# Two expert numbers packed into one value, read by TensorE one step ahead of the up products

## The diff under test

VectorE clips the expert numbers in float, and one more operation packs those of a pair, p = 8 * second + first. TensorE reads the packed value with one `value_load` and takes the numbers apart by a mask and a shift on registers. The reading for pair i + 1 stands right behind the up products of pair i.

```diff
-    owner_i = sb("owner_i", [P, ROUTED], I32)
+    owners = sb("owners", [P, ROUTED // BT], I32)
...
-            dve.tensor_scalar(owner_i[:], owner[:], float(EXPERTS - 1), None, ALU.min).then_inc(route, 1)
+            dve.tensor_scalar(owner[:], owner[:], float(EXPERTS - 1), None, ALU.min).then_inc(route, 1)
+            link(25)
+            pairs = owner[:].rearrange("p (j t) -> p j t", t=BT)
+            dve.scalar_tensor_tensor(owners[:], pairs[:, :, 1], float(EXPERTS), pairs[:, :, 0], ALU.mult, ALU.add)\
+                .then_inc(route, 1)
...
-                act.wait_ge(route, LINKS + 2)
+                act.wait_ge(route, LINKS + 3)
...
-        def up(i):
+        def owners_of(i):
+            j = i - SHARED2
+            if j < 0:
+                return [slice(EX - 1, EX)] * BT
+            if j == 0:
+                pe.wait_ge(route, LINKS + 2)
+            both = pe.value_load(owners[0:1, j:j + 1], min_val=0, max_val=EXPERTS * EXPERTS - 1)
+            return [bass.ds(both & (EXPERTS - 1), 1), bass.ds(both >> 3, 1)]
+
+        def up(i, chosen_by):
             wait(pe, h_done, i - 1)
...
-            if j == 0:
-                pe.wait_ge(route, LINKS + 1)
             if j >= 0:
                 pe.wait_ge(gx_low, j + 1)
-            if j < 0:
-                chosen_by = [slice(EX - 1, EX)] * BT
-            else:
-                chosen_by = [bass.ds(pe.value_load(owner_i[0:1, i:i + 1], min_val=0, max_val=EXPERTS - 1), 1)
-                             for i in range(2 * j, 2 * j + BT)]
...
         def experts():
-            expert = {}
+            expert = {0: owners_of(0)}
             product(CUT - 1, len(ORDER) - 4)
             for i in range(PARTS2 + 2):
                 if i < PARTS2:
-                    expert[i] = up(i)
+                    up(i, expert[i])
+                if i + 1 < PARTS2:
+                    expert[i + 1] = owners_of(i + 1)
                 if i == 1:
                     turn_sums(CUT - 1)
```

More of the change, by code:

```diff
@@ L2341, in up @@
             last.then_inc(up_done, 1)
-            return chosen_by
         def turn_hidden(i):
```

## The computation

```python
scores = sigmoid(xf @ gate_w.T)
_, sel = top_k(scores + expert_bias, 2)              # xf: 2048 tokens x 256
order = argsort(sel.reshape(-1), stable=True)        # the 4096 routed rows, sorted by expert
rin = xf[order // 2] * top_scores.reshape(-1)[order][:, None]
for e in range(8):
    m = (sel.reshape(-1)[order] == e)[:, None]
    h = silu(rin @ w1[e].T) * (rin @ w3[e].T)        # the up products, hidden width 128
    out_sorted = out_sorted + m * (h @ w2[e].T)      # the down products
routed = zeros.at[order // 2].add(out_sorted)
shared = silu(xf @ sw1.T) * (xf @ sw3.T) @ sw2.T
```

## Baseline

| | us |
|---|---|
| median of 3 runs | 1042.82 |
| lowest, highest | 1042.74, 1044.21 |
| the profiled execution | 1045.13 |
| its span | 1043.4 |
| TensorE (PE) busy in the span | 983.9 (94%) |
| VectorE (DVE) busy | 684.3 (66%) |
| ScalarE (ACT) busy | 563.2 (54%) |
| GpSimd (POOL) busy | 401.4 (38%) |

### One profiled run, no edit

How to read it: one execution, slowest core, us unless ns; L and a number is a source line. 1 busy time by engine, 2 the same in 40 slices (tenths; PEclk the granted TensorE clock), 3 DMA queues, 4 the chain that set the end, 5 groups by cost and what they waited for, 6 DMA issues and landing times. The chain is left out here.

```text
span 1043.4 us, 22955 instructions
## 1 busy us (share of the span) xinstructions
PE 983.9 (94%) x7996; PEld 823.7 (79%) x7996; DVE 684.3 (66%) x1605; ACT 563.2 (54%) x1328; POOL 401.4 (38%) x407
## 2 busy tenths in 40 slices
PE   4999999999999999999999999988799799999897
PEld 3888888888888888888888888877666698876665
DVE  6866566656664665665655666788777555548877
ACT  7545455545554544554544554457568645555553
POOL 6425233323332432432432523674346600035652
PEclk9999999999999999999999999999989999979989
DMA  5500100100100100100010000020202245432220
GB/s 212 215 1 1 52 1 2 50 0 0 50 0 0 50 0 0 50 0 0 0 50 0 0 1 1 2 82 2 67 16 77 85 128 162 142 112 72 86 87 21
DMA packets 29036, 49.05 MB, mean 47 GB/s; under 512 B 3293, under 2 KB 23773, under 8 KB 28893
## 3 DMA queue, kind: packets, MB, share of 16 engines
q1 hardware_dynamic: 25899, 39.81, 11.4%
q0 software_dynamic: 3072, 8.39, 2.5%
HBM read 34.43 MB, written 18.87 MB: 51 GB/s over the span
## 5 line engine op out<-in xcount | busy, mean ns | idle before, releaser
L494 POOL TENSOR_TENSOR gated_lo<-gated,gated_hi 128x512 fp32r<-128x512 f32 x63 | 81.7, 1297 | 344.8 <-ACT gated_hi L629 344.8
L725 DVE SCALAR_TENSOR_TENSOR gated<-th,two 128x512 f32<-128x512 f32 x64 | 44.0, 688 | 121.1 <-ACT sq L634 116.8
L742 DVE TENSOR_TENSOR acc<-bank,acc 128x512 f32<-128x512 f32 x128 | 88.0, 689 | 44.4 <-PE bank L1103 42.6
L951 PE MATMUL bank<-xn_hi,w_hi 128*128 128x512 f32 x254 | 107.5, 423 | 1.0 <-ACT q L584 1.0
L705 DVE TENSOR_TENSOR aw<-two,decay 128x256 f32<-128x256 f32 x256 | 106.1, 414 | 1.0 <-PE two L1023 1.0
L951 PE MATMUL bank<-xn_lo,w_hi 128*128 128x512 f32 x254 | 100.7, 397 | 0.0
L951 PE MATMUL bank<-xn_hi,w_lo 128*128 128x512 f32 x254 | 100.5, 396 | 0.0
L1042 PE MATMUL two<-aw,v 128*64 128x256 f32 (+1 forms) x1024 | 97.3, 332 | 0.0
L712 DVE TENSOR_TENSOR q_lo<-q,q_hi 128x512 fp32r<-128x512 f32 x64 | 51.0, 798 | 67.7 <-ACT q_hi L588 67.7
L1042 PEld LDWEIGHTS two<-aw,v 128*64 128x64 f32 x1024 | 63.5, 137 | 27.0 <-DVE aw L706 0.2
L502 POOL TENSOR_TENSOR ssq<-ssq,sq 128x512 f32<-128x512 f32 x64 | 83.8, 1309 | 0.0
(11 more groups left out here) (287 smaller groups left out, 2894.6 us busy)
## 6 DMA issues: line engine op xcount, KB each, us to landing
w_stage<-in_w SPq DMA_DIRECT2D x16, 640.5 KB, 5.0
parts<-xs SPq DMA_DIRECT2D x28, 256.0 KB, 2.2
wqkv<-rows SPq DMA_DIRECT2D x20, 256.0 KB, 2.9
raw<-in_w SPq DMA_DIRECT2D x4, 768.0 KB, 5.1
x<-in_x SPq DMA_DIRECT2D x4, 512.0 KB, 6.0
yg<-parts SPq DMA_DIRECT2D x8, 256.0 KB, 2.8
out<-xo SPq DMA_DIRECT2D x7, 256.0 KB, 2.2
wqkv<-in_wqkv SPq DMA_DIRECT2D x1, 776.0 KB, 9.4
```

What stands on the lines that cost most here:

```text
L494: pool.tensor_tensor(gated_lo[:, s % 2, :], gated[:], gated_hi[:, s % 2, :].bitcast(F32), ALU.subtract).then_inc(gated_split, 1)
L742: dve.tensor_tensor(part, out[:], part, ALU.add).then_inc(acc_done, 1)
L951: last = pe.matmul(out, a[:, i, c, cols], b[:, c, toks], start=(c == 0 and a is w_hi and b is xn_hi), stop=(c == CH - 1 and a is w_lo))
```

## Measured

The kernel now needs 0.9% less time.

| | before | after |
|---|---|---|
| median of 17 runs, us | 1041.42 | 1033.32 |
| lowest, highest, us | 1037.78, 1052.63 | 1028.13, 1039.21 |
| span of the profiled execution, us | 1043.4 | 1031.1 |

The ratio is 0.991, with a 95% interval of 0.989 to 0.993: 9.4 us faster (0.009 x 1041.42), between 7.3 and 11.5. The medians alone lie 8.1 us apart. Single executions of either kernel differ by more than 10 us, so the place of the gain is read from the routed stage and not from the spans.

A forecast was written before the change was run, and what follows sets the result against it. The prediction took TensorE's own instruction stream, with two expert-number readings a pair, to bound the routed pairs. It kept 8.6 us of the 10.2 us excess and predicted 1034.2 us, with a range of 1032.0 to 1039.0.

The forecast's parts named there:

- the routed pairs were bound by TensorE's own instruction stream: Twenty routed pairs, 853 to 917 us: TensorE has no slack; idle time before its up products is charged to issue.
- a reading costs 0.65 us of sequencer time: Ahead of each pair's first up product: two expert-number readings start 0.7 us apart, costing about 1.3 us together.
- the excess over the shared pairs' period was 10.2 us: Nineteen routed steps: 62.2 us against 52.3 at the shared pairs' 2.77 us, plus 0.3 for the first routed pair.
- 8.6 of the 10.2 us would be kept: Routed pairs: sequencer work falls from 3.27 to about 2.7 us a pair, just under the array's 2.77.
- the time would be 1034.2 us: Whole kernel: predicted time, range 1032.0 to 1039.0 us; chance of faster by over 0.2% 0.88.
- the one reading is better placed behind the twelve up products: Each routed pair: the remaining reading goes behind the up products, where the sequencer should be ahead again.
- the 1 us that the prediction took for its lead: Routed pairs: the sequencer runs about 1 us ahead of the array, and the two readings use that up.
- a slower end would come from mask and shift being worked out again for every product: Routed pairs: 50 ns on each of 18 products, 0.9 us against 0.65 saved, gives 1048 us; chance of slower 0.05.
- nothing else would become the bound: Routed pairs: transfers, ScalarE and VectorE have slack, 1.8 us of work each in 3.2; later stages simply start earlier.
- the sequencer's remaining work would be about 2.7 us: Per routed pair after the change: sequencer work falls from 3.27 to about 2.7 us, just under the array's 2.77.

## Looking back

### Why the prediction was right

The main cause: while it reads an expert number, TensorE's sequencer feeds nothing to the array, and with two readings a pair its total work, 3.30 us, was longer than the 2.77 us of array work, which is the period of the shared expert's pairs that read nothing. Packing takes one reading of 0.65 us away, and the array becomes the bound. With one packed reading left at the old place the routed pairs were as fast as with it moved (19 steps, from one pair's hidden transposes to those nineteen pairs on, in 52.20 and 52.25 us, against 62.22 before) and the kernel took 1032.53 us. With two readings moved one step ahead it took 1044.37 us, the same as the kernel before within its interval; its 19 steps took 60.29 us, so the move alone saved 1.9 us, at the two ends of the stage, and beside the packing it saved nothing.

Point by point:

- That the routed pairs were bound by TensorE's own instruction stream: right. Without any reading, the experts being fixed numbers, the 19 steps took 52.25 us, and with a third, unused reading each step took 3.94 us instead of 3.30.
- That a reading costs 0.65 us of sequencer time: right, 3.94 - 3.30 = 0.65 within rounding.
- That the excess over the shared pairs' period was 10.2 us: right, and all of it came back (19 steps 62.22 to 52.25 us, the first routed step 3.04 to 2.77).
- That 8.6 of the 10.2 us would be kept: this term was too small. Its only reason was that the sequencer would end just under the array's 2.77 us. All 10.2 us came back in the stage; idle time ahead of the up products went from 4.9 us to 0.0. The measured gain is 9.4 us (7.3 to 11.5), which holds both numbers, so only the trace of the stage shows the difference.
- That the time would be 1034.2 us: 0.9 us off, and part of that closeness is luck. It was counted from 1042.82 us, the median of three runs; the median of seventeen is 1041.42, from which 8.6 us would give 1032.8. Kept whole, 10.2 us from 1042.82 would have given 1032.6, just as near to the measured 1033.32 us.
- That the one reading is better placed behind the twelve up products, where the sequencer should be ahead again: this step brought nothing. With one reading just ahead of the up products the sequencer was 1.6 us ahead of the array when it began to read; the 1 us that the prediction took for its lead was what two readings a pair had left of it.
- That a slower end would come from mask and shift being worked out again for every product: it didn't happen. They cost one operation of 36 ns and one that grew from 46 to 91 ns, 0.08 us a pair.
- That nothing else would become the bound: right for the stage. The transfers went from 152 to 177 GB/s without a wait of TensorE.
- That the sequencer's remaining work would be about 2.7 us, just under the array's 2.77: borne out, but with less slack than it sounds. From the periods it is 3.30 - 0.65 + 0.08 = 2.73 us, an estimate. In the changed kernel the last thirteen readings, from 870.4 to 903.7 us, start some 2.77 us apart, the pace of the array. The lead, from a reading's start to the array's first work behind it in the program, was 1.4 us at 870.4 and 1.5 at 903.7. It had been 1.9 us at 861.7; it fell in the steps in which the down products, too, began to take their weights' addresses from registers and one reading took 688 ns instead of some 300. Behind that it neither shrank nor grew by more than 0.1 us, so the two run level, and more sequencer work in a pair would show before long. No run tried that with one reading a pair.

The Trainium skill, in "Perfetto Trace Analysis", section "Sequencer Loop", says that a sequencer pushes engine instructions into a queue and executes control instructions itself, in microcode. The traces agree: with two readings moved ahead, the array went on for 1.9 us after the start of a pair's first reading without a gap, as long as the lead was that long; once the lead was down to 1.4 us, of which the two readings took 1.3, it stood still 0.23 to 0.46 us in each step, ahead of transposes that wait for no number.

### What to carry to other kernels

Where an engine's idle time is charged to issue, add up its instruction stream's work for one step and compare it with the engine's work for that step: if the stream is longer, moving its slow instructions moves the gap and saves something at the ends at most (here 1.9 of 62.2 us), and only fewer or shorter ones help. The idle time itself is no measure of the loss: here it was 4.9 us of 10. Packing several small values into one register reading pays as long as taking them apart is cheap (here 0.08 us against 0.65). Once the stream is shorter than the engine's work, its slow instructions can stay next to their use, as long as the lead is longer than one of them (here 1.6 us against 0.65).

### What the runs showed that had not been expected

- The sequencer's lead over the array was larger than it looked: 1.6 us at the reading with one reading a pair.
- Single executions of one kernel differ by up to 15 us, more than the change brings, while the nineteen steps took 52.20 to 52.25 us in all three profiles with one reading or none. The stage behind took 126.4, 123.6, 125.3 and 121.8 us in the profiles of four kernels that don't differ there, at granted clocks of 0.90, 0.93, 0.95 and 0.94, and the stretch from 700 us to the nineteen steps had 0.96 in the changed kernel and 0.88 with its reading put back to the old place. A granted clock below 1 in these stretches is a mean of time at 2.4 and at 1.2 GHz; in the kernel before, for example, the 13 us from 927 to 940 have 0.50, while the array is busy throughout. The clock alone does not order the lengths (125.3 us at 0.95, 123.6 at 0.93), and what sets off the slower one was not looked into.
